# Row statistics of two rows in one bn_stats on VectorE, in all norms of a transformer kernel with experts

## The chip, the cores and the metric

One core of one Trainium2 chip runs the whole program in one launch. The metric is the device time in microseconds (us); the median over several executions is compared. The profile shows one execution, taken by the hardware profiler.

## What is computed

The input is x[8, 256, 128] in fp32, 2,048 rows of 128 numbers. Cut to what matters:

```python
x = _layernorm(x + _L0_attn_ref(x, ...), axis=-1)      # norm 1: 2048 rows of 128
x = _layernorm(x + _L0_ffn_ref(x, ...), axis=-1)       # norm 5: 2048 rows of 128

def _L0_ffn_ref(src, ...):
    ...
    x = _ln(src + attn, n1_g, n1_b)                    # norm 2: 2048 rows of 128
    logits = xr @ moe_gate_w + moe_gate_b
    top_v, top_i = jax.lax.top_k(logits, 2)
    chosen = jnp.max(top_i, axis=-1)
    def expert(W1, B1, G, Bt, W2, B2, rsc):
        hh = xr @ W1 + B1
        hh = jax.nn.gelu(_ln(hh, G, Bt), approximate=False)   # norm 3: rows of 256
        return (hh @ W2 + B2) * rsc + xr
    ...
    return _ln(x + moe.reshape(b, s, d), n2_g, n2_b)   # norm 4: 2048 rows of 128
```

`_L0_attn_ref` is twelve layers of attention without a softmax; the attention in `_L0_ffn_ref` has one. Every norm needs, for each row, the mean and the variance.

## The kernel before

The program is written engine by engine, with semaphores set and awaited by hand; each engine runs its own instructions in the order of the code. There is no scheduler. In order of time it has these stages:

- **Twelve layers** (up to about 176 us of the profile) on 128x128 matrices.
- **Norm 1** (177 to about 193 us). The residual is formed, turned to rows by TensorE into PSUM, in four quads of four 128-row tiles. For each quad, `statistics` (lines 1305 to 1312) on DVE runs four `bn_stats` and four `bn_aggr`, POOL's `rstd` (line 522) makes (variance + eps) ** -0.5 by an add and a pow, and then DVE (quads 0 and 2, line 1324) or ScalarE (quads 1 and 3, line 1089) writes the normalised rows. TensorE turns them back and projects them to queries and keys.
- **Attention with softmax** (about 200 to 330 us).
- **Norm 2** (326 to 349 us): `residual` (line 1409) calls `statistics` on the rows of X2 in SBUF, and `x2_norm` (line 1415) applies it. The rows are turned, the gate logits computed, the routing worked out on DVE, and POOL scatters the rows to DRAM, sorted by expert, with 16 indirect DMAs (line 596).
- **The block loop** (388 us to the end): the sorted rows come back in 11 pairs of 128-row blocks (NPAIR = 11), and each pair m goes through: TensorE turns it and multiplies by the first expert weights into PSUM (two blocks of 256 columns); `hidden_statistics` on DVE (norm 3); POOL's rstd; ScalarE normalises, TensorE turns, ScalarE does the gelu, TensorE multiplies by the second weights; `weighted_sum` on DVE forms the sum FT and takes its statistics (norm 4); POOL's `sum_rstd`; `block_sum` on DVE applies the norm and takes the statistics for norm 5; POOL's rstd; ScalarE's `output_rows`; POOL's `scatter_rows`, two indirect DMAs to the output.

The loop is software-pipelined. In step i DVE does `hidden_statistics(i+1)`, `weighted_sum(i-1)`, `shifts(i)`, `block_sum(i-1)`, and POOL does `hidden_and_block_rstd(i)` (lines 598 to 607; for the hidden rows of pair i+1 and the block rows of pair i-2 in one add and one pow), `sum_rstd(i-1)` (lines 609 to 613) and `scatter_rows(i-3)` (line 618). The pow of `hidden_and_block_rstd(i)` waits for DVE's statistics of step i; DVE's `shifts(i)` waits for that pow, and the second half of `block_sum(i-1)` for the pow of `sum_rstd(i-1)`.

`bn_stats` on DVE reads a row and writes six numbers per partition: count, mean and the sum of squared deviations of the elements at even places, and the same three of those at odd places. `bn_aggr` makes of them the mean and the variance of the whole row. Where DVE reads a result of its own, it waits for its own semaphore (`taken`, and s_st in `statistics`).

The tiles: ST, ST2, ST3, ST4 hold the six numbers, MV, MVX, MV3 mean and variance, VE, VEX, VE3 variance plus eps, RS, RSX, RS3 the reciprocal deviations, NBX the shift for ScalarE. STK is the memory that FT (the sums) lives in, ARENA that of X2 and of XS (the sorted rows, with the row's weight CSW and its eps CEPS beside them), PS is PSUM.

Of the kernel before, what the change touches and what calls it, by code (L numbers as in the profile page):

```python
# [38 lines left out]
NOWHERE = 1 << 20  # L39
HP = H // 2  # L40
# [12 lines left out]
def build(nc, x_d, lw_d, lb_d, fw, consts, out_d):  # L53
    ctx = ExitStack()
    with ctx:
# [70 lines left out]
        ST, MV, VE, RS = sb("ST", [P, NT, 6]), sb("MV", [P, NT, 2]), sb("VE", [P, NT]), sb("RS", [P, NT])  # L126
# [24 lines left out]
        ST2, MVX = sb("ST2", [P, 2, 2, 6]), sb("MVX", [P, 2, 4, 2])  # L151
        VEX, RSX, NBX = (sb(n, [P, 2, 4]) for n in ("VEX", "RSX", "NBX"))
        ST3, MV3, VE3, RS3 = sb("ST3", [P, 2, 6]), sb("MV3", [P, 2, 2, 2]), sb("VE3", [P, 2, 2]), sb("RS3", [P, 2, 2])
        ST4 = sb("ST4", [P, 2, 6])
# [90 lines left out]
        s_st = sem("statistics_taken")  # L245
# [72 lines left out]
        s_st2 = sem("expert_statistics_taken")  # L318
        s_mvx = sem("hidden_mean_variance")
        s_vex = sem("hidden_and_block_variance_plus_eps")  # L320
# [165 lines left out]
        def _(pool):  # L486
# [35 lines left out]
            def rstd(i):  # L522
                t = slice(4 * i, 4 * i + 4)
                pool.wait_ge(s_mv, i + 1)
                nc.gpsimd.tensor_scalar(VE[:, t], MV[:, t, 1], EPS, None, ALU.add).then_inc(s_ve, 1)  # L525
                pool.wait_ge(s_ve, i + 1)
                nc.gpsimd.tensor_tensor(RS[:, t], VE[:, t], NH[:, t], ALU.pow).then_inc(s_rs, 1)

            for i in range(4):
                rstd(i)  # L530
                if i % 2:
                    t = slice(4 * i, 4 * i + 4)
                    pool.wait_ge(s_rs, i + 1)
                    nc.gpsimd.tensor_tensor(VE[:, t], MV[:, t, 0], RS[:, t], ALU.mult).then_inc(s_nb0, 1)
                    pool.wait_ge(s_nb0, i // 2 + 1)
                    nc.gpsimd.tensor_scalar(NB[:, t], VE[:, t], -1.0, None, ALU.mult).then_inc(s_nb, 1)
# [42 lines left out]
            for i in range(4):  # L579
# [3 lines left out]
                nc.gpsimd.tensor_scalar(VE[:, t], MV[:, t, 1], EPS, None, ALU.add).then_inc(s_ve, 1)  # L583
# [14 lines left out]
            def hidden_and_block_rstd(i):  # L598
                u = i % 2
                if i + 1 < NPAIR:  # L600
                    pool.wait_ge(s_mvx, i + 2)
                if i >= 2:
                    pool.wait_ge(s_mv4, i - 1)
                k = slice(0 if i + 1 < NPAIR else 2, 4 if i >= 2 else 2)
                nc.gpsimd.tensor_scalar(VEX[:, u, k], MVX[:, u, k, 1], EPS, None, ALU.add).then_inc(s_vex, 1)
                pool.wait_ge(s_vex, i + 2)
                nc.gpsimd.tensor_tensor(RSX[:, u, k], VEX[:, u, k], NH[:, k], ALU.pow).then_inc(s_rsx, 1)  # L607

            def sum_rstd(m):
                pool.wait_ge(s_mv3, m + 1)  # L610
                nc.gpsimd.tensor_tensor(VE3[:, m % 2], MV3[:, m % 2, :, 1], XS[:, m, :, CEPS], ALU.add).then_inc(s_ve3, 1)
# [617 lines left out]
        def _(dve):  # L1229
# [75 lines left out]
            def statistics(src, i, k0):  # L1305
                for k in range(4):
                    o = nc.vector.bn_stats(ST[:, 4 * i + k, :], src(k))
                o.then_inc(s_st, 1)
                dve.wait_ge(s_st, k0 + i + 1)
                for k in range(4):  # L1310
                    o = nc.vector.bn_aggr(MV[:, 4 * i + k, :], ST[:, 4 * i + k, :])  # L1311
                o.then_inc(s_mv, 1)

            for i in range(4):
                dve.wait_ge(s_tok, i + 1)
                statistics(lambda k: PS[:, 4 + i, k * P:(k + 1) * P], i, 0)
                if i == 0:
                    residual_copied(2)
                if i in (1, 3):
                    j = i - 1  # L1320
                    dve.wait_ge(s_rs, j + 1)
                    for k in range(4):
                        n = 4 * j + k
                        o = nc.vector.tensor_scalar(XN[:, n, :], PS[:, 4 + j, k * P:(k + 1) * P], MV[:, n, 0:1], RS[:, n:n + 1],
# [84 lines left out]
            def residual(i):  # L1409
# [243 lines left out]
```

## Time and profile before

| | us |
|---|---|
| median of 3 runs | 466.57 |
| lowest, highest | 466.33, 467.96 |
| the profiled execution | 464.76 |
| its span, first to last instruction | 462.9 |
| busy in the span: PE | 400.7 (87%) |
| DVE | 271.9 (59%) |
| ACT (ScalarE) | 202.9 (44%) |
| POOL (GpSimd) | 128.4 (28%) |

The profiled execution is 1.81 us below the median. The busy shares are averages over stages with different limits; in the block loop PE is much less busy than over the span, and POOL much more. Spans on POOL are rough. A group's "idle before" names the releaser that the semaphores suggest, and where the named engine had long been done, it was another.

### The profile page before, as it was taken

What the parts mean: (1) busy time and instruction counts of PE and PEld (TensorE: products, weight loads), DVE (VectorE), ACT (ScalarE), POOL (GpSimd) and SP (SyncE); (2) the same over time, 40 slices, a digit from 0 to 9 for tenths busy, and PEclk for the clock granted to TensorE, in tenths of its full rate; (3) what the DMA queues carried; (4) which work ended last, traced back from release to release, by engine and by line L of the source; (5) the groups of instructions that cost most, each with busy time, mean ns of one, the idle gap of its engine ahead of it and who ended that gap; (6) DMA issues with size and microseconds to landing.
All of it is one profiled execution on the core that took longest, in us unless ns stands there. A gap on an engine that the chain in (4) does not pass through costs nothing.

```text
span 462.9 us, 9478 instructions
## 1 busy us (share of the span) xinstructions
PE 400.7 (87%) x3339; PEld 279.4 (60%) x3339; DVE 271.9 (59%) x686; ACT 202.9 (44%) x413; POOL 128.4 (28%) x185
## 2 busy tenths in 40 slices
PE   5999999999999998879899999999978399767630
PEld 5799999999999996443344444444544144555420
DVE  0554434445443447479799999992795300688860
ACT  2323243333334331681287877777211100777640
POOL 7820000000000002362111111110620472368885
PEclk9899999999999999899999999999999599999855
DMA  6841110111111700079622223331000124500000
GB/s 160 326 36 31 30 31 0 29 29 29 29 29 32 239 3 1 11 181 315 235 55 67 58 61 72 71 72 25 1 1 0 46 104 138 152 7 30 30 24 5
DMA packets 36203, 32.35 MB, mean 70 GB/s; under 512 B 8450, under 2 KB 31586, under 8 KB 35661
## 3 DMA queue, kind: packets, MB, share of 16 engines
q1 hardware_dynamic: 34700, 28.77, 22.8%
q0 software_dynamic: 1472, 3.18, 1.9%
q8 instruction: 18, 0.29, 0.3%
q14 instruction: 13, 0.10, 0.1%
HBM read 18.49 MB, written 13.84 MB: 70 GB/s over the span
## 4 chain that ended last, share of the span: by engine, by line
PE 65%; POOL 12%; DVE 11%; issue 4%; DMA 3%; ACT 3%; POOLq 0%; SPq 0%; ACTq 0%; DVEq 0%
PE PS L839 8%; PE PS L910 5%; PE PS L690 5%; PE PS L709 5%; PE PS L714 5%; PE PS L676 5%; PE PS L727 4%; PE PS L733 4%; PE PS L823 4%; POOL sorted_rows L596 3%; POOL out L618 3%; PE PS L851 2%; POOL RSX L607 2%; PE PS L846 2%; POOL RS L613 2%
## 5 line engine op out<-in xcount | busy, mean ns | idle before, releaser
L1043 ACT ACTIVATE ARENA<-PS 128x512 f32<-128x512 f32 (+1 forms) x96 | 58.0, 604 | 122.8 <-PE PS L690 42.6
L1154 ACT ACTIVATE PT<-PS 128x512 f32<-128x512 f32 x128 | 69.8, 601 | 37.7 <-PE PS L910 37.4
L1368 DVE TENSOR_REDUCE NM<-PS 128x4 f32<-128x1024 f32 x66 | 78.1, 1211 | 3.7 <-PE PS L823 2.9
L851 PE MATMUL PS<-XT,IDN 128*128 128x512 f32 (+1 forms) x116 | 53.5, 600 | 7.4 <-issue 7.4
L525 POOL TENSOR_SCALAR VE<-MV 128x4 f32<-128x4 f32 x4 | 0.9, 230 | 156.5 <-DVE MV L1311 156.5
L839 PE MATMUL PS<-PT,VS 128*32 128x256 f32 x512 | 40.9, 391 | 0.0
L851 PEld LDWEIGHTS PS<-XT,IDN 128*128 128x128 f32 x116 | 21.5, 197 | 30.0 <-issue 29.5
L1269 DVE TENSOR_TENSOR ARENA<-PS,IDN 128x512 f32<-128x512 f32 x24 | 16.6, 691 | 38.2 <-PE PS L714 38.2
L910 PE MATMUL PS<-STK 51*128 51x256 bf16 x256 | 36.0, 272 | 1.5 <-ACT PT L1154 0.5
L1278 DVE COPY ARENA<-PS 128x512 f32<-128x512 f32 x22 | 15.2, 691 | 26.8 <-PE PS L733 26.8
L1264 DVE TENSOR_TENSOR ARENA<-PS,MASK 128x512 f32<-128x512 f32 x24 | 15.6, 686 | 23.6 <-PE PS L701 23.5
L554 POOL CAST SH<-SHF 16x128 bf16<-16x128 f32 x16 | 4.5, 281 | 77.6 <-DVE SHF L1379 77.6
L823 PE MATMUL PS<-STK 48*128 48x256 bf16 x264 | 25.9, 274 | 0.0
L690 PE MATMUL PS<-ARENA 128*128 128x128 f32 x192 | 25.4, 288 | 0.0
L618 POOL DMA_INDIRECT out<-STK,ARENA x22 | 23.3, 1057 | 5.5 <-issue 3.7
L1541 DVE BATCH_NORM_STATS2 ST<-PS 128x6 f32<-128x256 f32 x22 | 8.1, 411 | 28.3 <-PE PS L994 28.3
L714 PE MATMUL PS<-ARENA 128*128 128x128 f32 x192 | 24.4, 280 | 0.0
L709 PE MATMUL PS<-ARENA 128*128 128x136 f32 x192 | 24.3, 279 | 0.1
L910 PEld LDWEIGHTS PS<-STK 51*128 51x128 bf16 x256 | 15.9, 94 | 14.0 <-ACT PT L1154 7.5
L676 PE MATMUL PS<-ARENA 128*128 128x128 f32 x176 | 24.4, 281 | 0.0
L690 PEld LDWEIGHTS PS<-ARENA 128*128 128x128 f32 x192 | 23.5, 200 | 0.0
L709 PEld LDWEIGHTS PS<-ARENA 128*128 128x128 f32 x192 | 23.1, 190 | 0.3 <-DVE ARENA L1264 0.3
(209 smaller groups left out, 750.1 us busy)
## 6 DMA issues: line engine op xcount, KB each, us to landing
ARENA<-in_lw SPq DMA_DIRECT2D x12, 321.0 KB
STK<-key_rows SPq DMA_DIRECT2D x18, 192.0 KB, 3.4
STK<-query_rows SPq DMA_DIRECT2D x18, 192.0 KB, 3.8
sorted_rows<-VS SPq DMA_DIRECT2D x2, 1430.0 KB, 7.7
ARENA<-sorted_rows SPq DMA_DIRECT2D x11, 260.0 KB, 2.8
key_rows<-ARENA SPq DMA_DIRECT2D x6, 384.0 KB, 7.3
query_rows<-ARENA SPq DMA_DIRECT2D x6, 384.0 KB, 8.6
W<-in_w SPq DMA_DIRECT2D x2, 1024.0 KB, 6.1
```

What stands on the lines that cost most here:

```text
L618: nc.gpsimd.indirect_dma_start(out_rows, bass.IndirectOffsetOnAxis(XS[:, m, k, CROW:CROW + 1].bitcast(u32), 0), FT[:, m % NFT, k, :], None ...
L676: last = mm(bank(g, 3)[:, (n % GB) * C:(n % GB + 1) * C], IA[:, 1 - u, n, :], RT[:, n, :], start=True, stop=True)
L690: last = mm(bank(g, 0)[:, b * C:(b + 1) * C], G[:, GB * g + b, :], W[:, CVT:CVT + C], start=True, stop=True)
L709: last = mm(bank(g, b // 2)[:, o:o + BQ], MF[:, GB * g + b, :], W[:, CQN:CQN + BQ], start=True, stop=True)
L714: last = mm(bank(g, 2)[:, b * C:(b + 1) * C], BT[:, GB * g + b, 0:C], W[:, CPT:CPT + C], start=True, stop=True)
L823: last = mm(PS[:, 2 * (j % 2) + g, hh * T:(hh + 1) * T], QS[rows(g, KMAX), slot, h, (j % 2) * P:(j % 2 + 1) * P], KS[rows(g, KMAX), slot, ...
L839: last = mm(PS[QW * k:QW * (k + 1), 6, 0:T], VS[:, slot, j % 2, 4 * (j // 2) + k, :], PT[:, (2 * j + k // 2) % 4, k % 2, :], start=j % 2 = ...
L851: mm(PS[:, 4, 0:width], IDN[:], XTF[:, 0:width], start=True, stop=True)
L910: o = mm(PS[:, 4 + k, hh * T:(hh + 1) * T], KS[rows(k, KEXP), r, h, (j % 2) * P:(j % 2 + 1) * P], QS[rows(k, KEXP), r, h, :], start=True, ...
L1043: copy = lambda out, in_: nc.scalar.activation(out, in_, ACT.Copy)
L1154: nc.scalar.activation(PT[:, (2 * j + k) % 4], PS[:, 4 + k, :].rearrange("p (h t) -> p h t", h=2), ACT.Exp).then_inc(s_exp, 1)
L1368: nc.vector.tensor_reduce(NM[:, slot, j // 4, :, h:h + 2, j % 2], PS[:, 2 * (j % 2):2 * (j % 2) + 2, :].rearrange("p g (h t) -> p g h t", ...
```

## The change

In every norm, one `bn_stats` now reads two rows at once, with the two rows interleaved: its access pattern takes element 0 of the first row, element 0 of the second row, element 1 of the first, and so on. The even places are then the first row and the odd places the second, and the six numbers that come out are (count, mean, sum of squared deviations) of either row. `bn_aggr` and DVE's wait between the two go. The sum of squared deviations is divided by the row's length where eps is added, which POOL's tensor_scalar does with a second operation (mult, add).

In `hidden_and_block_rstd` the hidden rows (256 long) and the block rows (128 long) now need different factors, so POOL's one add over four columns becomes two over two columns each; the pow stays one. In `weighted_sum`, variance plus the row's own eps (VE3) is formed by DVE instead of POOL; `sum_rstd` on POOL keeps its pow alone.

```diff
@@ -37,6 +37,7 @@
 RW = 2 * C + 4
 CEPS, CSW, CROW = 2 * C, 2 * C + 1, 2 * C + 2
 NOWHERE = 1 << 20
+MEA, SQ = 1, 2
 HP = H // 2
 QPARTS, KPARTS = (0, 0, 0, 1, 1, 2), (0, 1, 2, 0, 1, 0)
 NR = HD * len(QPARTS)
@@ -123,7 +124,7 @@
         ER = sb("ER", [P, 3, E])
         NH = sb("NH", [P, NT])
 
-        ST, MV, VE, RS = sb("ST", [P, NT, 6]), sb("MV", [P, NT, 2]), sb("VE", [P, NT]), sb("RS", [P, NT])
+        MV, VE, RS = sb("MV", [P, NT, 3]), sb("VE", [P, NT]), sb("RS", [P, NT])
 
         OT = QF
         late = STK[:].rearrange("p a b c d -> p (a b c d)").bitcast(fp32)
@@ -148,10 +149,9 @@
         B2P = sb("B2P", [P, E * C], bf16)
         ONE3 = sb("ONE3", [P, P], bf16)
 
-        ST2, MVX = sb("ST2", [P, 2, 2, 6]), sb("MVX", [P, 2, 4, 2])
+        MVX = sb("MVX", [P, 2, 4, 3])
         VEX, RSX, NBX = (sb(n, [P, 2, 4]) for n in ("VEX", "RSX", "NBX"))
-        ST3, MV3, VE3, RS3 = sb("ST3", [P, 2, 6]), sb("MV3", [P, 2, 2, 2]), sb("VE3", [P, 2, 2]), sb("RS3", [P, 2, 2])
-        ST4 = sb("ST4", [P, 2, 6])
+        MV3, VE3, RS3 = sb("MV3", [P, 2, 2, 3]), sb("VE3", [P, 2, 2]), sb("RS3", [P, 2, 2])
         NB = sb("NB", [P, NT])
         vals = VT[:].rearrange("p n h d -> p (n h d)")
         va = [0]
...
@@ -522,7 +520,7 @@
             def rstd(i):
                 t = slice(4 * i, 4 * i + 4)
                 pool.wait_ge(s_mv, i + 1)
-                nc.gpsimd.tensor_scalar(VE[:, t], MV[:, t, 1], EPS, None, ALU.add).then_inc(s_ve, 1)
+                nc.gpsimd.tensor_scalar(VE[:, t], MV[:, t, SQ], 1.0 / C, EPS, ALU.mult, ALU.add).then_inc(s_ve, 1)
                 pool.wait_ge(s_ve, i + 1)
                 nc.gpsimd.tensor_tensor(RS[:, t], VE[:, t], NH[:, t], ALU.pow).then_inc(s_rs, 1)
...
@@ -597,18 +595,19 @@
 
             def hidden_and_block_rstd(i):
                 u = i % 2
+                k = slice(0 if i + 1 < NPAIR else 2, 4 if i >= 2 else 2)
+                if i >= 2:
+                    pool.wait_ge(s_mv4, i - 1)
+                    nc.gpsimd.tensor_scalar(VEX[:, u, 2:4], MVX[:, u, 2:4, SQ], 1.0 / C, EPS, ALU.mult, ALU.add).then_inc(s_vel, 1)
                 if i + 1 < NPAIR:
                     pool.wait_ge(s_mvx, i + 2)
+                    nc.gpsimd.tensor_scalar(VEX[:, u, 0:2], MVX[:, u, 0:2, SQ], 1.0 / F, EPS, ALU.mult, ALU.add).then_inc(s_vex, 1)
+                    pool.wait_ge(s_vex, i + 2)
                 if i >= 2:
-                    pool.wait_ge(s_mv4, i - 1)
-                k = slice(0 if i + 1 < NPAIR else 2, 4 if i >= 2 else 2)
-                nc.gpsimd.tensor_scalar(VEX[:, u, k], MVX[:, u, k, 1], EPS, None, ALU.add).then_inc(s_vex, 1)
-                pool.wait_ge(s_vex, i + 2)
+                    pool.wait_ge(s_vel, i - 1)
                 nc.gpsimd.tensor_tensor(RSX[:, u, k], VEX[:, u, k], NH[:, k], ALU.pow).then_inc(s_rsx, 1)
 
             def sum_rstd(m):
-                pool.wait_ge(s_mv3, m + 1)
-                nc.gpsimd.tensor_tensor(VE3[:, m % 2], MV3[:, m % 2, :, 1], XS[:, m, :, CEPS], ALU.add).then_inc(s_ve3, 1)
                 pool.wait_ge(s_ve3, m + 1)
                 nc.gpsimd.tensor_tensor(RS3[:, m % 2], VE3[:, m % 2], NH[:, 0:2], ALU.pow).then_inc(s_rs3, 1)
@@ -1302,18 +1301,17 @@
             dve.wait_ge(s_wf, 16 * 7)
             nc.vector.tensor_scalar(SWB[:], EM[:], SWC[:, 0:1], None, ALU.mult).then_inc(s_swb, 1)
 
-            def statistics(src, i, k0):
-                for k in range(4):
-                    o = nc.vector.bn_stats(ST[:, 4 * i + k, :], src(k))
-                o.then_inc(s_st, 1)
-                dve.wait_ge(s_st, k0 + i + 1)
-                for k in range(4):
-                    o = nc.vector.bn_aggr(MV[:, 4 * i + k, :], ST[:, 4 * i + k, :])
+            def two_rows(out, two):
+                return nc.vector.bn_stats(out.rearrange("p k s -> p (k s)"), two.rearrange("p k c -> p c k"))
+
+            def statistics(src, i):
+                for k in (0, 2):
+                    o = two_rows(MV[:, 4 * i + k:4 * i + k + 2, :], src[:, k:k + 2, :])
                 o.then_inc(s_mv, 1)
 
             for i in range(4):
                 dve.wait_ge(s_tok, i + 1)
-                statistics(lambda k: PS[:, 4 + i, k * P:(k + 1) * P], i, 0)
+                statistics(PS[:, 4 + i, :].rearrange("p (k c) -> p k c", k=4), i)
                 if i == 0:
                     residual_copied(2)
                 if i in (1, 3):
...
@@ -1525,24 +1523,11 @@
             link(red(TEXP, LATER, ALU.add))
             nc.vector.tensor_copy(TEXPI[:], TEXP[:]).then_inc(s_te, 1)
 
-            count = [0]
-
-            def taken(ins):
-                count[0] += 1
-                ins.then_inc(s_st2, 1)
-                dve.wait_ge(s_st2, count[0])
-
             def hidden_statistics(m):
-                u = (m - 1) % 2
                 dve.wait_ge(s_h1, m + 1)
                 if m > 1:
                     dve.wait_ge(s_vex, m - 1)
-                for k in range(2):
-                    o = nc.vector.bn_stats(ST2[:, m % 2, k, :], PS[:, m % 2, k * F:(k + 1) * F])
-                taken(o)
-                for k in range(2):
-                    o = nc.vector.bn_aggr(MVX[:, u, k, :], ST2[:, m % 2, k, :])
-                o.then_inc(s_mvx, 1)
+                two_rows(MVX[:, (m - 1) % 2, 0:2, :], PS[:, m % 2, :].rearrange("p (k f) -> p k f", k=2)).then_inc(s_mvx, 1)
 
             def weighted_sum(m):
                 dve.wait_ge(s_y, m + 1)
@@ -1553,25 +1538,22 @@
                     o = stt(FT[:, m % NFT, k, :], PS[:, 6 + m % 2, k * C:(k + 1) * C], XS[:, m, k, CSW:CSW + 1], XS[:, m, k, 0:C], ALU.mult, ALU.add)
                 o.then_inc(s_f1, 1)
                 dve.wait_ge(s_f1, m + 1)
-                for k in range(2):
-                    o = nc.vector.bn_stats(ST3[:, k, :], FT[:, m % NFT, k, :])
-                taken(o)
-                for k in range(2):
-                    o = nc.vector.bn_aggr(MV3[:, m % 2, k, :], ST3[:, k, :])
-                o.then_inc(s_mv3, 1)
+                two_rows(MV3[:, m % 2], FT[:, m % NFT]).then_inc(s_mv3, 1)
+                dve.wait_ge(s_mv3, m + 1)
+                stt(VE3[:, m % 2], MV3[:, m % 2, :, SQ], 1.0 / C, XS[:, m, :, CEPS], ALU.mult, ALU.add).then_inc(s_ve3, 1)
 
             def shifts(i):
                 u = i % 2
                 k = slice(0 if i + 1 < NPAIR else 2, 4 if i >= 2 else 2)
                 dve.wait_ge(s_rsx, i + 2)
-                stt(NBX[:, u, k], MVX[:, u, k, 0], -1.0, RSX[:, u, k], ALU.mult, ALU.mult).then_inc(s_nbx, 1)
+                stt(NBX[:, u, k], MVX[:, u, k, MEA], -1.0, RSX[:, u, k], ALU.mult, ALU.mult).then_inc(s_nbx, 1)
 
             def block_sum(m):
                 u = (m + 2) % 2
                 dve.wait_ge(s_mv3, m + 1)
                 for k in range(2):
                     f = FT[:, m % NFT, k, :]
-                    o = stt(f, f, MV3[:, m % 2, k, 0:1], ROWS[:, 2, :], ALU.subtract, ALU.mult)
+                    o = stt(f, f, MV3[:, m % 2, k, MEA:MEA + 1], ROWS[:, 2, :], ALU.subtract, ALU.mult)
                 o.then_inc(s_f2, 1)
                 dve.wait_ge(s_rs3, m + 1)
                 dve.wait_ge(s_f2, 2 * m + 1)
@@ -1580,12 +1562,7 @@
                     o = stt(f, f, RS3[:, m % 2, k:k + 1], XS[:, m, k, C:2 * C], ALU.mult, ALU.add)
                 o.then_inc(s_f2, 1)
                 dve.wait_ge(s_f2, 2 * m + 2)
-                for k in range(2):
-                    o = nc.vector.bn_stats(ST4[:, k, :], FT[:, m % NFT, k, :])
-                taken(o)
-                for k in range(2):
-                    o = nc.vector.bn_aggr(MVX[:, u, 2 + k, :], ST4[:, k, :])
-                o.then_inc(s_mv4, 1)
+                two_rows(MVX[:, u, 2:4, :], FT[:, m % NFT]).then_inc(s_mv4, 1)
 
             hidden_statistics(0)
             shifts(-1)
```

How the block loop's instructions stand on DVE, for one step of the steady part (from `hidden_statistics` on), before; BN_STATS and BN_AGGR are `bn_stats` and `bn_aggr`, and x2 is one for each block of the pair:

```order
L1541 BN_STATS ST<-PS 128x6 x2
L1544 BN_AGGR MVX<-ST 128x2 x2
L1553 SCALAR_TENSOR_TENSOR STK<-PS,ARENA 128x128 x2
L1557 BN_STATS ST<-STK 128x6 x2
L1560 BN_AGGR MV<-ST 128x2 x2
L1567 SCALAR_TENSOR_TENSOR NBX<-MVX,RSX 128x4
L1574 SCALAR_TENSOR_TENSOR STK<-STK,MV,ROWS 128x128 x2
L1580 SCALAR_TENSOR_TENSOR STK<-STK,RS,ARENA 128x128 x2
L1584 BN_STATS ST<-STK 128x6 x2
L1587 BN_AGGR MVX<-ST 128x2 x2
```

and the same step on DVE in the changed kernel:

```order
L1305 BN_STATS MVX<-PS 128x6
L1538 SCALAR_TENSOR_TENSOR STK<-PS,ARENA 128x128 x2
L1305 BN_STATS MV<-STK 128x6
L1543 SCALAR_TENSOR_TENSOR VE<-MV,ARENA 128x2
L1549 SCALAR_TENSOR_TENSOR NBX<-MVX,RSX 128x4
L1556 SCALAR_TENSOR_TENSOR STK<-STK,MV,ROWS 128x128 x2
L1562 SCALAR_TENSOR_TENSOR STK<-STK,RS,ARENA 128x128 x2
L1305 BN_STATS MVX<-STK 128x6
```

Twelve instructions for statistics have become three, and one small operation (VE3) has come in.

One step on POOL in the steady part, before:

```order
L605 TENSOR_SCALAR VEX<-MVX 128x4
L607 TENSOR_TENSOR RSX<-VEX,NH 128x4
L611 TENSOR_TENSOR VE<-MV,ARENA 128x2
L613 TENSOR_TENSOR RS<-VE,NH 128x2
L618 DMA out<-STK,ARENA 2048x128 x2
```

and in the changed kernel:

```order
L601 TENSOR_SCALAR VEX<-MVX 128x2
L604 TENSOR_SCALAR VEX<-MVX 128x2
L608 TENSOR_TENSOR RSX<-VEX,NH 128x4
L612 TENSOR_TENSOR RS<-VE,NH 128x2
L617 DMA out<-STK,ARENA 2048x128 x2
```

The number of POOL's instructions in such a step is the same: VE3's add has gone, and the add for VEX stands twice. In the first three steps of the loop (i = -1 to 1) nothing is split, as there are only hidden rows, and in the last three (10 to 12) only the block rows are left.

## Rows read from the trace of the kernel before

**Rows 1.** Chain of waits, a loop step without scatter (start us, us, what)

```profile
404.12 1.03 POOL RSX L607
...
406.84 0.50 DVE ST L1584 x2
...
407.61 0.66 DVE ST L1541 x2
...
408.95 1.04 POOL RSX L607
```

**Rows 2.** Timeline, POOL in a steady loop step, with DVE's last aggregation

```profile
418.71 0.25 POOL L605 TENSOR_SCALAR VEX<-MVX 128x4 f32<-128x4 f32 x1
...
419.04 1.04 POOL L607 TENSOR_TENSOR RSX<-VEX,NH 128x4 f32<-128x4 f32 x1
...
420.07 0.19 POOL L611 TENSOR_TENSOR VE<-MV,ARENA 128x2 f32<-128x2 f32 x1
...
420.33 0.76 POOL L613 TENSOR_TENSOR RS<-VE,NH 128x2 f32<-128x2 f32 x1
...
421.27 1.18 POOL L618 DMA_INDIRECT out<-STK,ARENA  x1 [0.18 <-issue]
...
422.76 0.97 POOL L618 DMA_INDIRECT out<-STK,ARENA  x1 [0.30 <-DVE MVX L1587]
...
423.22 0.25 DVE L1544 BATCH_NORM_AGGREGATE MVX<-ST 128x2 f32<-128x6 f32 x2
...
423.75 0.25 POOL L605 TENSOR_SCALAR VEX<-MVX 128x4 f32<-128x4 f32 x1
```

**Rows 3.** Groups by shape, DVE and POOL (busy us, mean ns | idle before)

```profile
L1368 DVE TENSOR_REDUCE NM<-PS 128x4 f32<-128x1024 f32 x66 | 78.1, 1211 | 3.7 <-PE PS L823 2.9
...
L1541 DVE BATCH_NORM_STATS2 ST<-PS 128x6 f32<-128x256 f32 x22 | 8.1, 411 | 28.3 <-PE PS L994 28.3
...
L1557 DVE BATCH_NORM_STATS2 ST<-STK 128x6 f32<-128x128 f32 x22 | 5.4, 285 | 0.4
...
L1384 DVE RECIPROCAL RC<-PS 128x16 f32<-128x16 f32 x16 | 4.1, 255 | 10.1 <-PE PS L846 9.8
...
L1508 DVE RECIPROCAL QV<-R 128x16 f32<-128x16 f32 x1 | 0.3, 252 | 0.0
...
L1511 DVE TENSOR_TENSOR ARENA<-R,QV 128x16 f32<-128x16 f32 x1 | 0.2, 186 | 0.0
...
L1506 DVE TENSOR_TENSOR WS<-R,R 128x16 f32<-128x16 f32 x1 | 0.2, 174 | 0.0
...
L605 POOL TENSOR_SCALAR VEX<-MVX 128x2 f32<-128x2 f32 x6 | 1.4, 237 | 11.7 <-DVE MVX L1544 11.7
```

**Rows 4.** Timeline, the start of norm 1

```profile
179.66 1.03 PE L756 MATMUL PS<-XT,IR 128*128 128x256 f32 x4
...
179.85 0.89 DVE L1307 BATCH_NORM_STATS2 ST<-PS 128x6 f32<-128x128 f32 x4 [0.55 <-PE PS L762]
...
180.78 0.38 DVE L1311 BATCH_NORM_AGGREGATE MV<-ST 128x2 f32<-128x6 f32 x4
...
183.05 1.34 DVE L1324 TENSOR_SCALAR X<-PS,MV,RS 128x128 f32<-128x128 f32 x4
```

**Rows 5.** Busy time by stretch, norm 1 (columns: PE, PEld, DVE, ACT, POOL, granted clock)

```profile
186.00:187.00 1.00, 1.00 (x2) 0.35 (x2) 0.74 (x6) 1.00 (x4) 1.00 (x1) 0.50 0.00 0
```

**Rows 6.** Chain of waits in norm 2

```profile
331.45 1.72 PE PS L851 x4
...
337.48 0.88 DVE ST L1307 x4
...
341.02 0.66 PE PS L888 x4
```

**Rows 7.** Timeline, the first statistics of the block loop

```profile
391.18 0.76 DVE L1541 BATCH_NORM_STATS2 ST<-PS 128x6 f32<-128x256 f32 x2 [27.49 <-PE PS L994]
...
391.97 0.25 DVE L1544 BATCH_NORM_AGGREGATE MVX<-ST 128x2 f32<-128x6 f32 x2
```

More of the change, by code:

```diff
@@ L244, in build @@
         s_tok = sem("residual_transposed")
-        s_st = sem("statistics_taken")
         s_mv = sem("mean_variance_ready")
@@ L317, in build @@
         s_h1 = sem("hidden_done")
-        s_st2 = sem("expert_statistics_taken")
         s_mvx = sem("hidden_mean_variance")
-        s_vex = sem("hidden_and_block_variance_plus_eps")
+        s_vex, s_vel = sem("hidden_variance_plus_eps"), sem("block_variance_plus_eps")
         s_rsx = sem("hidden_and_block_rstd")
@@ L533, in _ @@
                     pool.wait_ge(s_rs, i + 1)
-                    nc.gpsimd.tensor_tensor(VE[:, t], MV[:, t, 0], RS[:, t], ALU.mult).then_inc(s_nb0, 1)
+                    nc.gpsimd.tensor_tensor(VE[:, t], MV[:, t, MEA], RS[:, t], ALU.mult).then_inc(s_nb0, 1)
                     pool.wait_ge(s_nb0, i // 2 + 1)
@@ L582, in _ @@
                 pool.wait_ge(s_mv, i + 5)
-                nc.gpsimd.tensor_scalar(VE[:, t], MV[:, t, 1], EPS, None, ALU.add).then_inc(s_ve, 1)
+                nc.gpsimd.tensor_scalar(VE[:, t], MV[:, t, SQ], 1.0 / C, EPS, ALU.mult, ALU.add).then_inc(s_ve, 1)
                 pool.wait_ge(s_ve, i + 5)
@@ L1323, in _ @@
                         n = 4 * j + k
-                        o = nc.vector.tensor_scalar(XN[:, n, :], PS[:, 4 + j, k * P:(k + 1) * P], MV[:, n, 0:1], RS[:, n:n + 1],
+                        o = nc.vector.tensor_scalar(XN[:, n, :], PS[:, 4 + j, k * P:(k + 1) * P], MV[:, n, MEA:MEA + 1], RS[:, n:n + 1],
                                                     ALU.subtract, ALU.mult)
@@ L1412, in residual @@
                 dve.wait_ge(s_xp, i + 1)
-                statistics(lambda k: X2[:, 4 * i + k, :], i, 4)
+                statistics(quad(X2, i), i)
             def x2_norm(i):
@@ L1417, in x2_norm @@
                 for n in range(4 * i, 4 * i + 4):
-                    o = stt(X2[:, n, :], X2[:, n, :], MV[:, n, 0:1], ROWS[:, 0, :], ALU.subtract, ALU.mult)
+                    o = stt(X2[:, n, :], X2[:, n, :], MV[:, n, MEA:MEA + 1], ROWS[:, 0, :], ALU.subtract, ALU.mult)
                 o.then_inc(s_xn, 1)
```

## The prediction

> **What bounds the kernel now.** I read the page's busy shares first, and put them aside: PE is busy for most of the span, but the change touches only DVE and POOL, so what counts is which stretches have one of them on the path. The chain of waits names them. DVE's statistics stand on it in norm 1, in norm 2 and in the block loop. The twelve layers, the softmax attention and the routing have no statistics.
>
> The block loop has two regimes. In its first steps there is no scatter yet, and the chain runs POOL's pow for RSX, VE's add, the pow for RS, DVE's L1580, the block statistics (starting at 406.84), the hidden statistics (on the chain from 407.61), VEX's add and the next pow: 408.95 - 404.12 = 4.83 us a step [rows 1]. There DVE's statistics are paid in full.
>
> Once the scatter has begun, the timeline shows POOL without a real gap: add, pow, add, pow, two scatters, 423.75 - 418.71 = 5.04 us a step [rows 2]. The idle 0.30 us ahead of the second scatter carries a DVE name, but such a gap also stands between the sixteen scatters before the loop, when DVE is idle, so I take it as POOL's own. DVE's last aggregation ends at 423.22 + 0.25 = 423.47, and VEX's add starts at 423.75, right at the end of the scatter (422.76 + 0.97 = 423.73): DVE is some 0.2 us early, and **POOL bounds the loop** from the fourth pow (408.95) to the end. What DVE saves there is worth nothing; only POOL's own instructions count.
>
> **What the new operation costs.** The trace has no interleaved `bn_stats`. Its number of elements has a price if the access pattern is free: DVE takes 1,211 ns for 1,024 elements and 411 for 256, so (1211 - 411) / 768 = 1.04 ns an element, and (411 - 285) / 128 = 0.98 between 256 and 128 [rows 3]. An interleaved pair of 256-long rows is then 411 + 256 x 1.04 = 0.68 us, where before two `bn_stats` and two `bn_aggr` ran from 391.18 to 391.97 + 0.25 = 392.22, 1.04 us [rows 7]: 0.36 saved. A pair of 128-long rows is 0.41, where the block statistics with their aggregation ran from 406.84 to about 407.61, 0.77 [rows 1]: 0.36 saved again. A quad (norms 1 and 2) becomes two such operations, 0.76 as the pair of rows 7 shows, against 180.78 + 0.38 - 179.85 = 1.31 [rows 4]: 0.55 saved.
>
> But consecutive elements now lie 512 B (SBUF) to 1 KB (PSUM) apart. The upper bound is dearer elements. The nearest rows speak both ways. The reciprocal that reads 16 far-apart elements of PSUM takes 255 ns, and the one that reads 16 adjacent ones of SBUF 252 [rows 3]: about 0.2 ns an element more. The product that writes 16 elements far apart takes 186 ns against 174 for adjacent ones [rows 3]: 0.75 ns an element more, nearly double. All operations in question here read far apart and write closely, so I take the reading row, 1.04 ns, and keep the doubled price (2.1 ns) as the other end. A gain below 1.04 I exclude: the pattern only loses adjacency.
>
> The Trainium skill ("Advanced Engine Details and Errata", section Memory Cachelines) speaks against the change: SBUF has lines of 16 bytes and PSUM of 8, at least two accesses to a line are needed to hide the latency, and a pattern with a new line at each access pays a penalty. By it each element here would pay, and the sum would be that of the first rival below; the reciprocal's row agrees little with it, the product's row more.
>
> **Norm 1.** Two quads come ahead of the first normalisation at 183.05 [rows 4]: 2 x 0.55 = 1.1. The copy between them waits for PE's product, which ends at 179.66 + 1.03 = 180.69, just behind the first quad's new end (180.61) but before its old end, so about 0.2 is lost: **-0.9**. Everything up to the softmax attention hangs in series behind it. An upside that I leave out of the sum: PE runs at half clock here (0.50 granted from 186 to 189) [rows 5], after idle time that gets shorter. If it kept its clock, up to 1 us more would be gained.
>
> **Norm 2.** Quad 0 is done long ahead. Quad 1 ends under PE's filling matmuls (331.45 + 1.72) [rows 6], which the program runs in any case: about 0.1. Quad 2 (337.48) is on the chain in full, and PE's x2_turned at 341.02 and all behind it waits for it [rows 6]: 0.5. Quad 3 runs while PE is behind: nothing. If that cover were gone, 0.5 more. **-0.6**.
>
> **Head of the loop**, to the fourth pow. First hidden statistics: 0.36, passed on through POOL, ScalarE's normalisation, the gelu and the second product to the first weighted sum. The second and third hidden statistics are off the path. Behind the first weighted sum: its statistics 0.36 less, VE's add on DVE instead of POOL (a hop of about 0.1 less, the add itself 0.19 at most either way), block statistics 0.36, hidden statistics 0.36: the third pow comes about 1.35 us earlier. In the next step the chain loses 0.36 + 0.36 and VE's 0.25 (420.07 to 420.33 in the same place, [rows 2]), but the hop overlaps shrink a little: 4.83 becomes about 4.00. ScalarE idles ahead of its next normalisation by more than the 0.83 saved, so it doesn't take over. Together **-2.2**.
>
> **The POOL-bound part.** VE's add goes from 9 steps (i = 3 to 11), 0.25 each (start of VE to start of RS) [rows 2]: -2.25. The split of VEX's add costs one more instruction of 237 ns [rows 3] in 6 steps (i = 4 to 9; the split at i = 2 and 3 hides under the hidden statistics, whose result is awaited between): +1.45. The second arithmetic operation in it I take as free. **-0.8**. Scatters and pows are unchanged. The new step is 5.04 + 0.24 - 0.25 = 5.03, against 4.0 of DVE's ring: POOL stays the bound.
>
> **Sum:** 0.9 + 0.6 + 2.2 + 0.8 = 4.5 us. The profiled execution of 464.76 (span 462.9) would become 460.3 (span 458.4). It is 1.8 below the median, so I take the difference to the median: 466.57 - 4.5 = **462.1 us**, 1.0% faster.
>
> **Rival 1: an interleaved element costs double**, 2.1 ns. The row of far-apart writes speaks for it, that of far-apart reads against. Then a 128-pair takes 0.68 instead of 0.77, a quad 1.3 as before, the hidden pair 0.145 + 512 x 2.08 = 1.21 instead of 1.04. Norms 1 and 2 gain nothing; the head loses 0.2 at its start and gains some 0.1 a step from VE's move; the steady part: from RS's end (420.33 + 0.76 = 421.09) to the end of DVE's last aggregation there are 423.47 - 421.09 = 2.38 us before [rows 2], and then 2.38 - 0.09 + 0.17 = 2.46 and a hop to POOL, against 2.66 on POOL to the next VEX: about a tie. What is left is POOL's 0.8 less a few tenths, 0.6: **466.0**, no change that can be measured.
>
> **Rival 2, slower: DVE becomes the bound in the loop.** Its place is the ring pow RSX, pow RS, L1580, block statistics, hidden statistics, VEX's add. It has 256 + 512 = 768 elements of the new kind, so at x ns an element it lasts about 4.00 + 0.768 (x - 1.04) us: it passes POOL's 5.03 at x = 2.4. At x = 3 it is 5.5, some 0.45 x 7 steps = 3.1 more; the quads take 1.8 instead of 1.3 (+1.4 for the three that count), the head loses 0.6 at its start and 0.65 in each of its two steps (+1.9), and POOL's 0.8 is gone: 466.57 + 6.4 = about **473.0**. From x of about 2.5 on the whole is slower by over 0.5%. Only a penalty larger than any row shows would do it.
>
> **Rival 3: the gain is there but smaller**, as POOL's instructions stretch beside a DVE that works more densely, or half a penalty (1.5 ns an element: norm 1 -0.4, norm 2 -0.35, head -1.1, POOL -0.8 = 2.7): **463.9**.
>
> **Chances.** What a measurement of this kernel can tell from no change is 0.5%, 2.3 us. The forecast 0.56, rival 3 0.14, rival 1 0.22, rival 2 0.08. The forecast's own range is 460.4 (with the clock's microsecond and a little) to 463.3; the range of 8 in 10 must reach to rival 1: 460.4 to 466.3. Of rival 3 some falls short of 0.5%: faster 0.68, same 0.24, slower 0.08.
>
> **What would show it.** Right: `bn_stats` groups of 0.41 (128-pairs) and 0.68 (hidden pair); the first normalisation 0.9 us earlier; the scatterless step near 4.0 us; steps of 5.03 later with DVE idle before NBX and POOL without gaps; no VE on POOL. Wrong: hidden pair of 1.2 us or more; steady steps other than 5.0; POOL idle before VEX's add with DVE as releaser (rival 2); add and pow on POOL longer than 0.24 and 1.04 (rival 3).

## The result, and the profile after

The changed kernel takes 459.05 us (median of 4 runs, 458.79 to 459.58) against 466.62 (4 runs, 466.33 to 467.96): 0.9834 of the time, 95% interval 0.9813 to 0.9854, 7.6 us less. In a later set of runs the two stood at 458.86 and 465.91, 7.05 us less. I had forecast 462.1, 4.5 us less; the gain is more than half as large again, and the time lies below my range, which began at 460.4. The direction was right, the size was not. Of the executions of the kernel before that the last experiments are set against, two, at 474.15 and 478.11 us with a lower granted clock (0.92 and 0.91), are slow ones and left out.

The interleaved operation costs what I took. The groups of the changed kernel by shape (busy us, mean ns | idle before), answering to [rows 3]:

```profile
L1305 DVE BATCH_NORM_STATS2 MVX<-PS 128x6 f32<-128x512 f32 x11 | 7.5, 684 | 29.5 <-PE PS L993 29.5
...
L1305 DVE BATCH_NORM_STATS2 MVX<-STK 128x6 f32<-128x256 f32 x11 | 4.7, 432 | 0.4
...
L1305 DVE BATCH_NORM_STATS2 MV<-PS 128x6 f32<-128x256 f32 x8 | 2.9, 418 | 0.6 <-PE PS L761 0.6
```

The hidden pair takes 0.684 us (forecast 0.68), a pair of 128-long rows 0.42 to 0.43 (0.41). On POOL the same view shows two groups that are shorter than before; I had put neither in the sum:

```profile
L612 POOL TENSOR_TENSOR RS<-VE,NH 128x2 f32<-128x2 f32 x11 | 7.7, 698 | 1.7 <-DVE VE L1543 1.7
...
L604 POOL TENSOR_SCALAR VEX<-MVX 128x2 f32<-128x2 f32 x11 | 2.2, 198 | 13.1 <-DVE MVX L1305 12.6
```

VEX's add over two columns takes 198 ns instead of 237 [rows 3], and the pow for RS about 0.69 instead of 0.76 [rows 2]. The timeline of POOL in a steady step of the changed kernel, answering to [rows 2]:

```profile
431.89 1.06 POOL L617 DMA_INDIRECT out<-STK,ARENA  x1 [0.19 <-issue]
...
434.31 0.19 POOL L601 TENSOR_SCALAR VEX<-MVX 128x2 f32<-128x2 f32 x1
...
434.58 0.20 POOL L604 TENSOR_SCALAR VEX<-MVX 128x2 f32<-128x2 f32 x1
...
434.86 1.04 POOL L608 TENSOR_TENSOR RSX<-VEX,NH 128x4 f32<-128x4 f32 x1
...
435.89 0.69 POOL L612 TENSOR_TENSOR RS<-VE,NH 128x2 f32<-128x2 f32 x1
...
436.76 1.07 POOL L617 DMA_INDIRECT out<-STK,ARENA  x1 [0.19 <-issue]
```

From scatter to scatter it is 436.76 - 431.89 = 4.87 us, not the 5.03 of the forecast, and POOL still has no gap but its own. The first scatter of the pair takes 1.06 us where it took 1.18. The shorter adds gave less than they seem to, as c3 shows below. DVE now waits a full 1.22 us for the pow ahead of NBX.

Where the time went, by landmarks of the two traces (start of the operation named; the last column is what each stretch added):

| landmark | before | after | difference | of this stretch |
|---|---|---|---|---|
| first softmax score product | 228.15 | 227.28 | -0.87 | norm 1 to attention -0.87 |
| DVE takes the last logits | 352.50 | 350.91 | -1.59 | norm 2 -0.72 |
| first turn of the block loop | 388.78 | 387.96 | -0.82 | routing, scatter, fills +0.77 |
| fourth pow for RSX | 408.95 | 405.68 | -3.27 | head of the loop -2.45 |
| end of the last scatter | 459.46 | 453.70 | -5.76 | POOL-bound part -2.49 |

"Fourth pow" counts as the prediction does, from loop step 0; the pow for the hidden rows of pair 0, ahead of the loop, is not counted. Norm 1 (-0.9), norm 2 (-0.6) and the head (-2.2) are near the forecast. The POOL-bound part gave 2.5 instead of 0.8. A second pair of traces (b1 and a1, below) gives -1.14, -0.80, +0.38, -2.31 and -2.54 for the same stretches, 6.4 us in all: the POOL-bound part repeats best. The rest of the 7.6 is not in the first pair: further traces of the kernel before, below, end later than the shown one.

### The profile page after: what moved, and what is told of

Read it like the earlier page. It is cut to its first block, busy times and chain, and to the rows that moved or that the text cites. A ratio compares the mean times of both kernels' runs of the same rounds, so it can differ in the third digit from the quotient of the medians.

```text
span 457.1 us, 9339 instructions
## 1 busy us (share of the span) xinstructions
PE 400.4 (88%) x3339; PEld 280.0 (61%) x3339; DVE 259.3 (57%) x550; ACT 202.7 (44%) x413; POOL 124.9 (27%) x182
## 4 chain that ended last, share of the span: by engine, by line
PE 66%; POOL 12%; DVE 8%; issue 5%; DMA 4%; ACT 3%; POOLq 0%; SPq 0%; DVEq 0%; ACTq 0%
PE PS L838 8%; PE PS L689 5%; PE PS L909 5%; PE PS L708 5%; PE PS L713 5%; PE PS L675 5%; PE PS L726 5%; POOL out L617 4%; PE PS L732 4%; PE PS L822 4%; POOL sorted_rows L594 3%; PE PS L850 3%; DMA ARENA<-sorted_rows 3%; PE PS L845 2%; DVE NM L1366 2%
## 5 line engine op out<-in xcount | busy, mean ns | idle before, releaser
L1305 DVE BATCH_NORM_STATS2 MVX<-PS 128x6 f32<-128x512 f32 x11 | 7.5, 684 | 29.5 <-PE PS L993 29.5
L617 POOL DMA_INDIRECT out<-STK,ARENA x22 | 22.3, 1012 | 5.5 <-issue 5.5
```

Source lines behind the costliest of these rows:

```text
L617: nc.gpsimd.indirect_dma_start(out_rows, bass.IndirectOffsetOnAxis(XS[:, m, k, CROW:CROW + 1].bitcast(u32), 0), FT[:, m % NFT, k, :], None ...
```

## The experiments

Unless said otherwise a run's time is its median, and "before" is the kernel before on the same chip. The runs stand on three chips, where before takes 465.91, 465.69 and 465.04; the changed kernel's 458.86 comes from the first of them. Steady step: mean distance of the pows for RSX over the six steps behind the fourth pow.

**A second trace of each kernel** (b1, a1), unchanged.

> The kernel before, unchanged, for a second trace. Its shown trace has a span of 462.9 us and an own time of 464.76, 1.8 below the median of its runs, while the changed kernel's trace (span 457.1, time 459.05) stands at its median. Theory A (the typical run of before loses some 1.8 us in a place that its shown trace did not): a time of 466 to 467, a span of about 464.7, and a half-clock stretch of TensorE somewhere that the first trace lacks (the first scatter later than 363.84). Theory B (the profile only reads low): time 466 to 467 with the same landmarks, 363.84, 388.78 and 459.46 within 0.3.

> The changed kernel, unchanged, for a second trace and more times. 458.8 to 459.6 us. If where TensorE falls to half clock is the same from run to run, the stretch from 199 to 203 us is again at half clock and 186 to 189 is not.

The second trace of before came at 465.09 us, with the first scatter at 364.01, the first turn at 389.20 and the end at 459.86: little different. The changed kernel came again at 458.86 (458.57 to 459.04), steady step 4.863. Before ran between 463.81 and 468.45 in 13 runs, the changed kernel within half a microsecond in 4. Its second trace has the half-clock stretch from 199 to 202 us again (granted clock 0.51) and none from 186 to 189 (1.00). Neither theory on the missing 1.8 us was borne out by this one; it took two more traces.

**The change in the norms alone (a2), and in the loop alone (a3)**: the edits of `statistics`, of the two rstd's over MV and of what reads MV; or those of the block loop.

```diff
-                for k in range(4):
-                    o = nc.vector.bn_stats(ST[:, 4 * i + k, :], src(k))
+                for k in (0, 2):
+                    o = two_rows(MV[:, 4 * i + k:4 * i + k + 2, :], src[:, k:k + 2, :])
```

> The change in norms 1 and 2 alone, the block loop as before. By the two traces norm 1 gives 0.9 up to the first normalisation and norm 2 another 0.8, of which the start of the loop gives back 0.8. Theory A (gains add up by stage, and the 1.8 us between the shown trace of before and its median sit in norm 1 or the clock there): 463.0 to 464.5. Theory B (the extra is all in the loop): 465.0 to 466.0.

> The change in the block loop alone, norms 1 and 2 as before. The loop from 388 us to the end gave 4.9 us between the two traces (my sum had 3.0). Theory A: 461.0 to 462.3, with a steady step of 4.86 us. Theory B (the extra is all in the loop): 459.5 to 460.9. By my sum of the forecast it would be 463.6.

Norms alone: 463.86 against 465.91, 2.05 less (ratio 0.9959, 0.9928 to 0.9991), in the range of A. Loop alone: 461.05, 4.9 less (ratio 0.9888, 0.9836 to 0.9940), steady step 4.862; again A. 2.05 + 4.86 = 6.9, and both together give 7.05: **the parts add up** within their intervals, and the loop, at 4.9 instead of my 3.0, holds most of the miss.

**VE's add back on POOL** (c1). The changed kernel with

```diff
+                pool.wait_ge(s_mv3, m + 1)
+                nc.gpsimd.tensor_tensor(VE3[:, m % 2], MV3[:, m % 2, :, SQ], XS[:, m, :, CEPS], ALU.add).then_inc(s_ve3, 1)
```

and without DVE's.

> The changed kernel with VE3 formed by POOL again, by one add (its division by the row's length is left out, so norm 4 comes out scaled). POOL's steady step of 4.863 us gets the add back, 0.25 from start to start. Theory A (the pow for RS and the first scatter are shorter in the changed kernel, 0.69 and 1.06 against 0.76 and 1.18, because VE's add no longer stands ahead of them on POOL): 0.76 and 1.18 are back, step 5.25 to 5.3, total 3 to 4 us slower than the changed kernel, 462 to 463. Theory B (they are shorter because DVE's aggregations are gone): 0.69 and 1.06 stay, step 5.11, 461 to 462.

462.90 us, 4.0 above the changed kernel; the step is 5.268, as A says:

```profile
422.55 0.19 POOL L612 TENSOR_TENSOR VE<-MV,ARENA 128x2 f32<-128x2 f32 x1
422.82 0.76 POOL L614 TENSOR_TENSOR RS<-VE,NH 128x2 f32<-128x2 f32 x1
423.76 1.14 POOL L619 DMA_INDIRECT out<-STK,ARENA  x1 [0.18 <-issue]
```

The timeline (c1) shows the pow at 0.76 again and the first scatter at 1.14, with DVE's aggregations gone all the same. So this instruction of 0.19 us costs 5.268 - 4.863 = **0.405 us** a step here: 0.26 for itself, 0.07 for the pow behind it, 0.08 for the scatter. I had counted 0.25.

**VE's add on DVE in the kernel before** (c2), the same part alone:

```diff
-                nc.gpsimd.tensor_tensor(VE3[:, m % 2], MV3[:, m % 2, :, 1], XS[:, m, :, CEPS], ALU.add).then_inc(s_ve3, 1)
+                dve.wait_ge(s_mv3, m + 1)
+                tt(VE3[:, m % 2], MV3[:, m % 2, :, 1], XS[:, m, :, CEPS], ALU.add).then_inc(s_ve3, 1)
```

> The kernel before with VE3 formed by DVE, the one part alone; statistics stay as they were. Theory A (neighbour on POOL): step 5.045 - 0.25 - 0.19 = 4.6, if DVE can follow; pow RS 0.69, first scatter 1.06; total 3 to 4 us faster than before. Theory B (aggregations): pow 0.76, scatter 1.18, step 4.80, 2 to 2.5 us faster. DVE's chain from the end of RS to VEX is 2.47 us with the hop, so it may become the bound at 4.8 in either case; then the durations alone tell.

464.05 against 465.69, 1.6 less (ratio 0.9948, 0.9923 to 0.9974); step 4.795. The pow for RS is 0.690 in this kernel, aggregations and all, which is A's durations again; but the first scatter stays between 1.10 and 1.18, and the step is B's number, for the reason named: DVE has become the bound. In every other step its timeline of POOL has a gap of 0.12 between the pows:

```profile
420.42 1.04 POOL L607 TENSOR_TENSOR RSX<-VEX,NH 128x4 f32<-128x4 f32 x1
421.58 0.69 POOL L611 TENSOR_TENSOR RS<-VE,NH 128x2 f32<-128x2 f32 x1
```

The first scatter takes 1.18 in the steps with that gap and 1.10 in those without, though no add stands ahead of it in either: VE's add is not all that sets its length. Taking work off POOL is worth 1.6 us without the shorter statistics, and c1, which has the shorter statistics and all its adds on POOL, gains 2.8 on the kernel before (462.90 against 465.69), all of it outside the steady steps, which are longer than before at 5.268. Together the two parts give 7.05: each needs the other.

**The form of POOL's add** (c3). The kernel before with the same sum written as two operations, in all three places:

```diff
-tensor_scalar(VEX[:, u, k], MVX[:, u, k, 1], EPS, None, ALU.add)
+tensor_scalar(VEX[:, u, k], MVX[:, u, k, 1], 1.0, EPS, ALU.mult, ALU.add)
```

> The kernel before with POOL's add of eps written as a multiplication by 1 and an add in one instruction, nothing else. Theory A (the form with two operations is the shorter one on POOL): its 0.250 (four columns) and 0.237 us (two columns) become about 0.20, the steady step 5.00, total within 0.5 us of before or up to 0.7 faster. Theory B (they were shorter for another reason, such as the column stride of 3 in place of 2): unchanged at 0.25 and 0.24, step 5.045.

The groups of c3 and those of c2, which keeps the old form:

```profile
L605 POOL TENSOR_SCALAR VEX<-MVX 128x4 f32<-128x4 f32 x7 | 1.4, 193 | 2.9 <-DVE MVX L1544 2.5
```

```profile
L605 POOL TENSOR_SCALAR VEX<-MVX 128x4 f32<-128x4 f32 x8 | 1.9, 241 | 5.4 <-DVE MVX L1542 5.3
```

**The instruction with two operations is the shorter**, by some 50 ns, with the data unchanged. But it gains next to nothing, for it also starts later. The timeline of c3, in the place of [rows 2]:

```profile
425.32 1.12 POOL L618 DMA_INDIRECT out<-STK,ARENA  x1 [0.19 <-issue]
426.74 0.98 POOL L618 DMA_INDIRECT out<-STK,ARENA  x1 [0.30 <-DVE MVX L1587]
427.79 0.19 POOL L605 TENSOR_SCALAR VEX<-MVX 128x4 f32<-128x4 f32 x1
428.07 1.04 POOL L607 TENSOR_TENSOR RSX<-VEX,NH 128x4 f32<-128x4 f32 x1
```

The add starts 0.07 us behind the end of the second scatter (426.74 + 0.98 = 427.72), where in the kernel before it starts 0.02 behind it. From the end of the scatter to the pow it is 0.35 in c3 and 0.35 to 0.36 before. The step is 4.985 instead of 5.045 all the same, because the first scatter takes 1.12 us instead of 1.18. Why, no run here tells, nor why the instruction with more to do is shorter. The total, 465.61 against 465.69 (ratio 0.9999, 0.9978 to 1.0020), cannot show 0.5 us.

From before through c3 and c1 to the changed kernel the steady step goes 5.045, 4.985, 5.268, 4.863. The rise of 0.283 from c3 to c1 is mostly the split of VEX's add: a second add and the gap to the next instruction, 0.27. The three differences add up by construction, so their sum proves nothing more. The last steps of the loop, where nothing is split, are the check: the two before the last pow take 4.69 us in before, 4.65 in c1 and 4.23 in the changed kernel, so there too VE's add is worth 0.42.

**The price of the pattern alone** (c4). The changed kernel with its pairs read in order:

```diff
-                ... two.rearrange("p k c -> p c k"))
+                ... two)
```

> The changed kernel with the same instructions reading their two rows one after the other instead of interleaved; the statistics are then of even and odd places of both rows, so the norms' values are not the reference's. It prices the pattern alone. Theory A (no penalty): the groups stay at 684 (512 elements, PSUM), 431 (256, SBUF) and 418 (256, PSUM) ns, the time at 459. Theory B (a small penalty is hidden in them): they fall to 677, 415 and 411, and the time by up to 0.5.

```profile
L1305 DVE BATCH_NORM_STATS2 MVX<-PS 128x6 f32<-128x512 f32 x11 | 7.5, 685 | 28.6 <-PE PS L993 28.6
...
L1305 DVE BATCH_NORM_STATS2 MVX<-STK 128x6 f32<-128x256 f32 x11 | 4.7, 427 | 0.4
...
L1305 DVE BATCH_NORM_STATS2 MV<-STK 128x6 f32<-128x256 f32 x11 | 4.7, 427 | 0.4
```

The groups of c4 show 685 ns in order against 684 interleaved (PSUM, 1 KB apart), and 427 against 431 and 432 (SBUF, 512 B apart). Norm 1's groups (256 elements, PSUM) show 415 against 418. That is theory A to within 5 ns, and the one run took 458.51 us. DVE's read of fp32 elements that alternate between far places costs at most 5 ns in 430.

**The last adds of the loop on DVE too** (d1). POOL keeps pows and scatters; DVE forms VEX behind the hidden statistics:

```diff
+            def with_eps(i):
+                u = i % 2
+                if i >= 2:
+                    dve.wait_ge(s_mv4, i - 1)
+                    nc.vector.tensor_scalar(VEX[:, u, 2:4], MVX[:, u, 2:4, SQ], 1.0 / C, EPS, ALU.mult, ALU.add).then_inc(s_vel, 1)
+                if i + 1 < NPAIR:
+                    dve.wait_ge(s_mvx, i + 2)
+                    nc.vector.tensor_scalar(VEX[:, u, 0:2], MVX[:, u, 0:2, SQ], 1.0 / F, EPS, ALU.mult, ALU.add).then_inc(s_vex, 1)
```

> The changed kernel with the last two adds of the loop (VEX, both halves) formed by DVE too, behind the hidden statistics; POOL keeps the pows and scatters. Theory A (POOL is the bound of the steady steps, and each add that it loses comes off in full with its hop, 0.27 and 0.28 us, and a little of its neighbours): step 4.863 - 0.55 = 4.3 or a little less, the last three steps 0.3 shorter each, 454 to 455.5 us. Theory B (DVE or ScalarE takes over at once): step 4.6 or more, 457 or more, with POOL idle ahead of the pow.

**454.03 us** (453.43 to 455.14, 6 runs) against 465.04, ratio 0.9755, 0.9722 to 0.9788: 4.8 us below the changed kernel's 458.86, the fastest version here. The step is 4.295 by the mean of six; the first of them takes 4.59 and the five behind it 4.24, where the changed kernel's take 4.87. POOL is still the bound, as its timeline shows:

```profile
414.46 0.71 POOL L607 TENSOR_TENSOR RS<-VE,NH 128x2 f32<-128x2 f32 x1
415.35 1.04 POOL L612 DMA_INDIRECT out<-STK,ARENA  x1 [0.18 <-issue]
416.69 0.97 POOL L612 DMA_INDIRECT out<-STK,ARENA  x1 [0.30 <-issue]
417.67 1.05 POOL L603 TENSOR_TENSOR RSX<-VEX,NH 128x4 f32<-128x4 f32 x1
418.70 0.69 POOL L607 TENSOR_TENSOR RS<-VE,NH 128x2 f32<-128x2 f32 x1
```

The 0.27 and 0.28 us of the two adds came off in full, and some 0.08 more: the gap of 0.07 ahead of the first add has gone too, and the first scatter takes 1.04 instead of 1.06. DVE idles 0.34 us ahead of NBX in such a step, so there is little cover left.

**Fewer fill matmuls ahead of the loop** (d2), 20 for 24 in the changed kernel.

```diff
-            keep_busy(24, 4 * P)
+            keep_busy(20, 4 * P)
```

> The changed kernel with 20 instead of 24 of TensorE's fill matmuls ahead of the block loop (their result is used nowhere). Theory A (the loop's start gained less than the stages before it because TensorE's fills, not the arrival of the sorted rows, now end last): the first turn at about 387.0 instead of 387.64 to 387.96, 0.6 to 1 us faster, 458.0 to 458.4. Theory B (the rows' arrival bounds it): no change, and if TensorE falls to half clock in the gap, 0 to 1 us slower.

459.42 us (457.24 to 460.21): no gain, theory B. The stretches of its trace show why (columns PE, PEld, DVE, ACT, POOL, granted clock, DMA):

```profile
385.00:386.00 1.00, 0.00 (x0) 0.00 (x0) 0.00 (x0) 0.00 (x0) 0.00 (x0) 1.00 0.84 215
...
387.00:388.00 1.00, 0.89 (x5) 0.38 (x3) 0.00 (x0) 0.38 (x1) 0.00 (x0) 0.50 0.32 36
388.00:389.00 1.00, 1.00 (x4) 0.67 (x4) 0.00 (x0) 0.38 (x1) 0.00 (x0) 0.50 0.89 274
```

The first turn did come early, at 386.77 instead of 387.64 and 387.96: with 24 fills, PE ends them after the first rows have arrived. But PE had idled 2.3 us by then, its granted clock was 0.50 (1.2 GHz) for the three microseconds that follow, and the pow for RSX ahead of the loop came at 391.42, where the two traces of the changed kernel have 391.40 and 391.05. So theory A was right about what ends last, and wrong about its worth.

**Two more traces of before** (d3, d4).

> The kernel before, unchanged, a third trace. Its runs lie between 463.8 and 468.5, its two traces so far at 464.8 and 465.1. Theory A (the spread sits in the steady steps of the loop, where DVE is just ahead of POOL): a slow execution has steps longer than 5.05. Theory B (it sits where TensorE falls to half clock): steps of 5.05, and landmarks of norm 1 or of the fills later by 1 to 2 us.

> The same as the third trace, once more, to catch an execution at 466 us or above; expectations as there.

They came at 467.14 and 465.68 us, with steady steps of 5.048 and 5.045: the spread is not there, against theory A. Theory B has the clock right and the place not: in the third trace the attention from the first score product to the last `normalise` but one took 103.4 us instead of 102.0. Its stretch from 228 to 240, and the same of the first trace, where the granted clock is the sixth column:

```profile
228.00:240.00 12.00, 10.98 (x113) 4.13 (x114) 9.18 (x10) 8.46 (x17) 0.70 (x2) 0.86 0.29 73
```

```profile
228.00:240.00 12.00, 11.29 (x134) 4.87 (x134) 10.85 (x13) 9.87 (x20) 1.39 (x4) 1.00 0.31 71
```

In the fourth, the turn of the first hidden rows ran at half clock (0.51 from 395 to 398 us) and the loop's head was some 0.4 us longer. The four traces end at 459.46, 459.86, 461.85 and 460.47, the two of the changed kernel at 453.70 and 453.45: 6.8 us between the means, where the first pair had 5.8. That accounts for the 7.05 of the second set of runs but for some 0.2. In the first set, with before at 466.62, the last half microsecond has no trace.

## Why the prediction missed

- **What bounds the kernel**: right. The loop has two regimes, and POOL bounds the second. The scatterless step was forecast at 4.00 and is 405.68 - 401.81 = 3.87; POOL has no gaps in the steady steps but those of its own.
- **The new operation's price**: right, and with it the fall of rivals 1 and 2. The rule of the Trainium skill ("Advanced Engine Details and Errata", Memory Cachelines), by which a new line at each access pays, does not show for DVE's fp32 reads: 685 ns in order and 684 interleaved. The row of far-apart writes in [rows 3] may be another matter; no run here tests it. Rival 3 fell too: POOL's instructions did not stretch beside the denser DVE; the pow for RS and the first scatter became shorter.
- **Norm 1, -0.9**: right. From the first statistics to the first normalisation it was 183.05 - 179.85 = 3.20 us and is 182.08 - 179.75 = 2.33, 0.87 less. What I named as an upside, that PE would keep its full clock, came too, but the shorter statistics are not needed for it. The stretches of the changed kernel show 1.00 where [rows 5] has 0.50, and 0.59 from 199 to 202, where before has 1.00:

```profile
186.00:189.00 3.00, 2.73 (x13) 1.46 (x12) 1.54 (x4) 1.56 (x4) 1.24 (x3) 1.00 0.00 0
199.00:202.00 3.00, 3.00 (x5) 1.26 (x5) 1.81 (x3) 1.84 (x4) 2.65 (x2) 0.59 0.64 187
```

  The kernel with the change in the loop alone (a3), whose norm 1 is that of before, shows the same pattern, a little later:

```profile
186.00:189.00 3.00, 2.27 (x8) 0.99 (x8) 2.69 (x17) 2.25 (x6) 2.50 (x4) 1.00 0.00 0
202.00:205.00 3.00, 3.00 (x7) 1.22 (x7) 2.10 (x3) 2.52 (x6) 2.09 (x2) 0.62 0.33 95
```

  So does c2, with norm 1 unchanged as well. With the full clock the turn of the last quad starts 8.2 us behind the first normalisation, in these two as in the changed kernel, and 9.3 in the kernel before; the half-clock stretch that follows takes that back. From the first normalisation to the first score product it is 45.10 in before, 45.20 in the changed kernel and 45.17 in a3. What moves the stretch is not known.
- **Norm 2, -0.6**: -0.72. Quad 1 was not covered as fully as I thought: the turn behind PE's filling matmuls gained 0.27 where I had taken 0.1 (it starts 1.06 earlier, at 332.21 instead of 333.27, and 0.79 of that came with the stages before).
- **Head of the loop, -2.2**: -2.45, and the start of the loop gave 0.77 back, which I had not forecast. PE's 24 fills ahead of the loop run partly at half clock (0.50 from 366 to 369 us in both kernels). They took 22.80 us before and 23.69 after, and now end at 388.13, 1.3 us after the first rows have landed (386.86); before, the rows landed at 388.74 and the fills ended at 388.84.
- **The POOL-bound part, -0.8: this is the term that failed.** It gave -2.49, and -2.54 in the second pair. The step that failed is "Scatters and pows are unchanged", which put their change at nothing. The pow for RS went from 0.76 to 0.69 us in 9 steps, and the first scatter behind it from 1.18 to 1.06 in 7 steps and from 1.15 to 1.06 in the last 2: 0.6 + 0.8 + 0.2 = 1.6 us. c1 shows that 0.07 and 0.08 of that a step come back when VE's add returns to POOL; the rest of the scatter's change has no shown cause. The terms that I did count came near: VE's add was 0.26 a step for my 0.25, the second add 0.27 for my 0.24, and the second arithmetic operation was free, as I had taken it. I took an instruction's price as its own start-to-start time and left the durations of its neighbours as they stood.
- **The time made against one trace.** I scaled the sum onto a median of 466.57 and took the 1.8 us between them as a constant. It was not: two further traces of before are longer where TensorE's granted clock is lower, in places that change from execution to execution, and the changed kernel's runs show hardly any such spread. Why the changed kernel is spared is not settled. My range had room for the clock in a single stage only.

## What to carry to other kernels

Where one engine runs without a gap, count its instructions, not its busy time, and look at what stands behind each: here each small add of some 0.19 us cost 0.28 to 0.41 us a step. Moving the adds to an engine with slack gave 4.0 us (VE's) and 4.8 (VEX's), more than the 2.8 of the shorter statistics that made the slack. Work out first which engine will be the bound after the edit, and test the halves apart: alone they gave 2.8 and 1.6, together 7.05. A shorter instruction is a gain only if the next one starts earlier. Before calling a clock stretch an effect of an edit, look for it in a kernel without the edit. Take several traces of the kernel before, and compare their landmarks, before adding a sum to a median.

## What the runs showed of the hardware

- DVE's `bn_stats` reads fp32 pairs interleaved at 512 B (SBUF) and 1 KB (PSUM) as fast as in order: 431 ns interleaved and 427 in order for 256 elements, 684 and 685 for 512. One operation over 512 elements (0.684 us) replaces two and two aggregations (1.04).
- POOL's tensor_scalar over 4 columns takes 0.193 us with two arithmetic operations and 0.241 to 0.250 with one, but behind a scatter the first starts 0.07 after its end and the second 0.02: the next instruction starts at the same distance, 0.35.
- In POOL's gapless steps a pow of 2 columns takes 0.76 us where another small operation that makes its input stands right ahead of it, and 0.69 where DVE made the input. That is not the whole rule: in the first steps of the loop, where POOL waits, the kernel before has one of 0.69 with the add ahead of it (at 400.63, after POOL had idled 1.56 us), and the changed kernel one of 0.81 without. The first indirect DMA behind it takes 1.12 to 1.18 with the add and 1.06 without, but 1.10 to 1.18 in c2, also without. The cause is not settled; what DVE does beside them was not varied by itself.
- TensorE's half-clock stretch around norm 1 stands at 186 to 192 us in the four traces of before and in c3, at 199 to 205 in both traces of the changed kernel and in five other kernels, two of which have norm 1 as before, and nowhere from 183 to 205 in c4 and d1. What decides it is not shown.
- After 2.3 us without work TensorE ran three microseconds at a granted clock of 0.50, and the first four turns of the loop took 1.37 us instead of 0.60 (d2).
